# Graph attention with two layer norms: the second norm on ScalarE behind the next attention, and returned states left in PSUM

## What was changed

- The second layer norm: VectorE subtracts, sums and scales the mean, and goes on to the next batch's attention. One period later ScalarE squares each of the 12 tiles with the mean as bias and accumulates, and takes the root (`last_deviation`, after the copies of `adjT` and before `factors`); VectorE computes scale and bias (`last_scale`); ScalarE applies them tile by tile (`last_normalise`, after `factors`). The last batch does this behind its own period.
- The returned states go to two PSUM banks, one in each slot of the ring, in one round; VectorE reads them there, with no copy to SBUF. The next transposes into the ring wait until they are read. The ranking no longer waits for them.
- The residual x is loaded into the gathered tile of the batch once the attention has read it, no longer into the buffer of y; the next gather into that tile waits for the addition. The store of y stands behind the loads of four adjacency tiles in the queue, and the load of the batch after next's x stands behind this store.
- On VectorE, the keys of group 3 are taken before `list_states`, `dense` stands after `split`, the first aggregation sum before `row_scores`, and `return_onehots` after the sums 1 and 2.

```diff
@@ returned states, TensorE
             def return_states(b):
+                pe.wait_ge(adjT_ready, RING_ACT0 + T * min(b.j + 2, B))
...
                 for half, (t0, t1) in enumerate(HALVES):
-                    if half:
-                        pe.wait_ge(returned_ready, 2 * b.j + 1)
                     for t in range(t0, t1):
                         for k in range(3):
-                            pe.matmul(returned_ps[:, t - t0, :], onehot_g[:, t, :], states_upper[:, k, t // 3, :],
+                            pe.matmul(returned[:, half, t - t0, :], onehot_g[:, t, :], states_upper[:, k, t // 3, :],
...
@@ aggregate_and_extract, TensorE
+                pe.wait_ge(returned_read, b.j + 1)
@@ ScalarE
-            def copy_returned(b):
-                for half, (t0, t1) in enumerate(HALVES):
-                    act.wait_ge(returned_ps_ready, 2 * b.j + half + 1)
-                    act.copy(returned[:, t0:t1, :], returned_ps).then_inc(returned_ready, 1)
...
+            def last_deviation(b):
+                act.wait_ge(mean_ready, b.j + 1)
+                for t in range(T):
+                    last = act.activation(sq[:, t, :], centred[:, t, :], ACT.Square, bias=last_stat[:, 0, t:t + 1],
+                                          accum_out=last_stat[:, 1, t:t + 1])
+                last.then_inc(last_squared, 1)
+                act.wait_ge(last_squared, b.j + 1)
+                act.activation(last_stat[:, 2, :], last_stat[:, 1, :], ACT.Sqrt, bias=eps[:, :], scale=1.0 / F
+                               ).then_inc(last_std_ready, 1)
+
+            def last_normalise(b):
+                act.wait_ge(scale_ready, b.j + 1)
+                for t in range(T):
+                    last = act.activation(y[:, t, :], centred[:, t, :], ACT.Identity, scale=last_stat[:, 3, t:t + 1],
+                                          bias=last_stat[:, 4, t:t + 1])
+                last.then_inc(y_ready, 1)
@@ period, ScalarE
                     copy_adjT(next_b, range(EARLY + 3, T))
-                copy_returned(b)
+                if b.j:
+                    last_deviation(batches[b.j - 1])
                 factors(b)
+                if b.j:
+                    last_normalise(batches[b.j - 1])
...
-                root(2 * b.j + 2)
@@ finish, VectorE
-                a = s(dve.tensor_tensor(u, x1[:, :, :], messages, ALU.subtract))
-                s.after(a)
-                normalise(s, 2 * b.j + 2)
-                dve.tensor_tensor(y, y, over_features(stat[:, 3, :]), ALU.mult).then_inc(y_ready, 1)
+                dve.wait_ge(y_stored, Y0 + 48 * b.j)
+                a = s(dve.tensor_tensor(centred, x1[:, :, :], messages, ALU.subtract))
+                s.after(a)
+                a = s(dve.tensor_reduce(last_stat[:, 0, :], centred, X, ALU.add))
+                s.after(a)
+                dve.tensor_scalar(last_stat[:, 0, :], last_stat[:, 0, :], -1.0 / F, None, ALU.mult
+                                  ).then_inc(mean_ready, 1)
+
+            def last_scale(b):
+                s = Steps(dve, last_step, b.j)
+                dve.wait_ge(last_std_ready, b.j + 1)
+                s.after(s(dve.reciprocal(last_stat[:, 3, :], last_stat[:, 2, :])))
+                dve.tensor_tensor(last_stat[:, 4, :], last_stat[:, 0, :], last_stat[:, 3, :], ALU.mult
+                                  ).then_inc(scale_ready, 1)
@@ period, VectorE
                 attend = attend_lists(b)
+                if next_b:
+                    take_keys(next_b, (3,))
                 list_states(b, attend)
                 row_states(b, attend)
                 if next_b:
-                    take_keys(next_b, (3, 4))
+                    take_keys(next_b, (4,))
...
+                if b.j:
+                    last_scale(batches[b.j - 1])
                 merge = merge_tops(b)
...
-                dense(b)
                 agg = Steps(dve, agg_step, STEPS_AGG * b.j)
                 split(b)
+                dense(b)
...
-                    return_onehots(next_b)
                     extract_quarters(next_b, quarters)
+                aggregate(b, (0,))
                 if next_b:
                     row_scores(next_b)
-                aggregate(b, range(0, 3))
+                aggregate(b, (1, 2))
+                if next_b:
+                    return_onehots(next_b)
@@ queue of loads and stores
             def load_residual(b):
-                sp.wait_ge(y_stored, Y0 + 48 * b.j)
-                row_dmas(sp, x, b.j, residual, False, residual_loaded)
+                sp.wait_ge(gathered_read, ATTEND0 + b.j + 1)
+                row_dmas(sp, x, b.j, residual[b.p], False, residual_loaded)
...
-                if b.j:
-                    store_y(batches[b.j - 1])
                 load_residual(b)
                 if after_next:
                     load_adj(after_next, range(4))
+                if b.j:
+                    store_y(batches[b.j - 1])
+                if after_next:
                     load_x(after_next)
```

More of the change, by code:

```diff
@@ L29 @@
 STEPS_KEYS, STEPS_KINDS, STEPS_RANK, STEPS_Q, STEPS_ATTEND, STEPS_MERGE, STEPS_AGG = (
-    6, 14, 4, 5, 18, 18, 8)
+    6, 14, 4, 5, 18, 19, 3)
 STEPS_SPAN, STEPS_DRANK, STEPS_LONG, STEPS_LIST = (
@@ L145, in gat_resnorm_kernel @@
         shared_top = sb("shared_top", [P, HEADS])
-        returned = sb("returned", [P, T, SW])
+        d_transposed = sb("d_transposed", [P, 2 * P])
         returned_top = sb("returned_top", [P, T * HEADS])
@@ L156, in gat_resnorm_kernel @@
         stat = sb("stat", [P, 4, T])
+        last_stat = sb("last_stat", [P, 5, T])
+        eps = sb("eps", [P, 1])
         x1_parts = sb("x1_parts", [P, T, 3, F])
@@ L161, in gat_resnorm_kernel @@
         y = uc
-        residual = uc
+        centred = uc
         inv_degree = sb("inv_degree", [P, T])
@@ L193, in gat_resnorm_kernel @@
         d_weightsT = prod[:, T * P // 2:T * P // 2 + T * P].rearrange("p (t e) -> p t e", t=T)
+        residual = [gathered[p][:, :, :].rearrange("p a c -> p (a c)")[:, 0:T * F].rearrange("p (t f) -> p t f", t=T)
+                    for p in range(2)]
         d_x = u
@@ L199, in gat_resnorm_kernel @@
         d_weights = [[d_flat[p][:, (k + 1) * N:(k + 2) * N] for k in range(2)] for p in range(2)]
-        d_rowT = returned[:, :, :].rearrange("p t w -> p (t w)")[0:F, 0:P]
-        d_selfT = returned[:, :, :].rearrange("p t w -> p (t w)")[:, P:2 * P]
+        d_rowT = d_transposed[0:F, 0:P]
+        d_selfT = d_transposed[:, P:2 * P]
         d_row = sb("d_row", [P, F])
@@ L235, in gat_resnorm_kernel @@
         tops_ps = misc[:, 0:4 * HEADS].rearrange("p (q h) -> p q h", q=4)
-        returned_ps = misc[:, 0:6 * SW].rearrange("p (t w) -> p t w", t=6)
+        returned = ring_flat[:, 0:4:2, 0:T // 2 * SW].rearrange("p b (t w) -> p b t w", w=SW)
         quarter_sum_ps = misc[0:QROWS, 6 * SW:6 * SW + F + HEADS]
@@ L281, in gat_resnorm_kernel @@
         state_step = sem("state_step")
-        returned_ps_ready, returned_ready, factor_in_ready, factor_ready = (
-            sem("returned_ps_ready"), sem("returned_ready"), sem("factor_in_ready"), sem("factor_ready"))
-        residual_loaded = sem("residual_loaded")
+        returned_ps_ready, returned_read, factor_in_ready, factor_ready = (
+            sem("returned_ps_ready"), sem("returned_read"), sem("factor_in_ready"), sem("factor_ready"))
+        residual_loaded, residual_added = sem("residual_loaded"), sem("residual_added")
         var_ready, std_ready = sem("var_ready"), sem("std_ready")
+        mean_ready, last_squared, last_std_ready, last_step, scale_ready = (
+            sem("mean_ready"), sem("last_squared"), sem("last_std_ready"), sem("last_step"), sem("scale_ready"))
+        d_parts_step, d_parts_ready = sem("d_parts_step"), sem("d_parts_ready")
         split_step, parts_ready = sem("split_step"), sem("parts_ready")
@@ L321, in gat_resnorm_kernel @@
         KEY_BANK = (2, 2, 2, 0, 1, 2)
-        starts = ((agg_ps_ready, AGG0), (agg_read, AGG0), (gathered_read, ATTEND0), (parts_ready, ATTEND0),
+        starts = ((agg_ps_ready, AGG0), (agg_read, AGG0), (gathered_read, ATTEND0), (residual_added, ATTEND0), (parts_ready, ATTEND0),
                   (d_out_ready, LONG0), (d_scores_read, LONG0), (weightsT_by_act, LONG0),
@@ L453, in _ @@
                 sp.dma_start(table[p][0:1, :], w_all[F:F + 1, OTHER:SELF]).then_inc(dram_init, 16)
-            sp.wait_ge(cleared, 5)
+            sp.wait_ge(cleared, 4)
             sp.dma_start(dense_x1_dram.rearrange("(p a) f -> p (a f)", p=P),
@@ L508, in _ @@
             pool.memset(sq, 0.0).then_inc(cleared, 1)
-            pool.memset(residual, 0.0).then_inc(cleared, 1)
             pool.memset(gathered[0][:, :, :], 0.0).then_inc(cleared, 1)
@@ L520, in gather_rows @@
                 pool.wait_ge(table_written[b.p], 48 * (b.r + 1))
-                pool.wait_ge(gathered_read, ATTEND0 + b.j - 1)
+                pool.wait_ge(residual_added, ATTEND0 + b.j - 1)
                 for t in range(T):
```

(83 more changed lines are left out.)

## The computation

```python
# graph attention, 4 heads of 16; f_self, f_other, feats are projections of x
scores = f_self @ f_other.T                      # per head
masked = leaky_relu(a * scores, 0.2) / sqrt(16) + where(a == 0, -1e9, 0)
attn = softmax(masked) * (a != 0)
x = layernorm(x + relu(attn @ feats + bias))
# mean over the neighbours
x = layernorm(x + (a / clip(sum(a, axis=2), 1)) @ x)
```

## Where the time went without the edit

| | before |
|---|---|
| time, median of 3 runs | 668.08 us (667.82 to 668.67) |
| the profiled execution's own time, its span | 665.87 us, 664.1 us |
| busy: TensorE matmul / VectorE / ScalarE / GpSimd | 412.9 / 454.7 / 233.7 / 391.9 us |
| share of the chain that ended last: VectorE / TensorE / issue / ScalarE / DMA | 37% / 35% / 11% / 8% / 7% |
| VectorE idle time in front of the aggregation's sums (L1356) | 68.9 us |
| mean granted TensorE clock, share of full speed | 0.804 |

### Its profile

How to read it: one execution, slowest core, us unless ns; L and a number is a source line. 1 busy time by engine, 2 the same in 40 slices (tenths; PEclk the granted TensorE clock), 3 DMA queues, 4 the chain that set the end, 5 groups by cost and what they waited for, 6 DMA issues and landing times.

```text
span 664.1 us, 13364 instructions
## 1 busy us (share of the span) xinstructions
PE 412.9 (62%) x5170; PEld 389.4 (59%) x5170; DVE 454.7 (68%) x1154; ACT 233.7 (35%) x345; POOL 391.9 (59%) x368
## 2 busy tenths in 40 slices
PE   0784754569567676679556956777566955280253
PEld 0674743568557675569546956667556954270252
DVE  8313613886688758884888578865888488859544
ACT  0263432234443345146413534334514651121111
POOL 8047777477727772777557772777187755770000
PEclk9989886788887797579768888779757976696667
DMA  5299398729971798559863997288745871222001
GB/s 165 95 320 335 91 278 211 240 70 248 251 258 41 199 274 210 146 147 223 241 217 88 239 247 250 53 223 245 227 122 147 227 217 29 56 44 51 3 0 24
DMA packets 75650, 112.11 MB, mean 169 GB/s; under 512 B 45796, under 2 KB 57798, under 8 KB 75558
## 3 DMA queue, kind: packets, MB, share of 16 engines
q1 hardware_dynamic: 64550, 87.85, 41.3%
q0 software_dynamic: 11008, 23.05, 18.8%
HBM read 101.26 MB, written 9.61 MB: 167 GB/s over the span
## 4 chain that ended last, share of the span: by engine, by line
DVE 37%; PE 35%; issue 11%; ACT 8%; DMA 7%; DVEq 1%; SPq 0%; ACTq 0%
PE mid L813 15%; DMA adj_in<-in_adj_dram 7%; PE mid L639 6%; PE ring L620 5%; ACT adjT L881 5%; DVE work L1328 2%; DVE work L1330 2%; DVE stat L1332 2%; PE misc L674 2%; DVE stat L1324 2%; DVE work L1305 2%; PE misc L677 2%; DVE onehot_g L1115 2%; DVE prod L1187 2%; PE mid L608 2%
## 5 line engine op out<-in xcount | busy, mean ns | idle before, releaser
L516 POOL DMA_INDIRECT gathered<-table,index x192 | 222.2, 1157 | 154.1 <-DVE index L1044 102.6
L881 ACT CAST adjT<-ring 128x1536 fp8e4<-128x1536 bf16 x96 | 133.2, 1404 | 92.0 <-PE ring L620 46.1
L813 PE MATMUL mid<-x_parts,adjT 128*128 128x192 bf16 (+3 forms) x1152 | 119.5, 266 | 36.9 <-DVE x_parts L1348 34.7
L813 PEld LDWEIGHTS mid<-x_parts,adjT 128*128 128x128 fp8e4 (+3 forms) x1152 | 109.1, 106 | 41.1 <-DVE x_parts L1348 36.1
L639 PE MATMUL mid<-key_mat,adjT 128*128 128x128 f16 (+1 forms) x1248 | 95.4, 234 | 51.2 <-ACT adjT L881 50.4
L516 POOL DMA_INDIRECT gathered<-table,list_index x96 | 105.8, 1102 | 29.2 <-issue 27.1
L620 PE MATMUL ring<-ident_bf,adj_in 128*128 128x128 bf16 (+3 forms) x1152 | 88.9, 235 | 45.0 <-DMA adj_in<-in_adj_dram 22.6
L639 PEld LDWEIGHTS mid<-key_mat,adjT 128*128 128x128 fp8e4 (+1 forms) x1248 | 83.1, 105 | 55.6 <-issue 42.7
L620 PEld LDWEIGHTS ring<-ident_bf,adj_in 128*128 128x128 bf16 (+3 forms) x1152 | 80.7, 110 | 49.4 <-DMA adj_in<-in_adj_dram 24.9
L1356 DVE TENSOR_REDUCE prod<-mid 128x128 f32<-128x384 f32 x48 | 26.0, 554 | 68.9 <-PE mid L813 68.9
L1055 DVE MAX8 keys<-mid 128x8 f32<-128x252 f32 x96 | 36.1, 417 | 53.8 <-PE mid L639 53.2
(11 more groups left out here) (194 smaller groups left out, 689.6 us busy)
## 6 DMA issues: line engine op xcount, KB each, us to landing
adj_in<-in_adj_dram SPq DMA_DIRECT2D x88, 750.0 KB
table<-proj SPq DMA_DIRECT2D x8, 704.0 KB
adj_in<-in_adj_dram SPq DMA_DIRECT2D x8, 468.8 KB
gathered<-table,index POOLq DMA_INDIRECT x192
x_in<-in_x_dram SPq DMA_DIRECT2D x8, 352.0 KB
work<-in_x_dram SPq DMA_DIRECT2D x8, 352.0 KB
out_dram<-work SPq DMA_DIRECT2D x8, 352.0 KB
gathered<-table,list_index POOLq DMA_INDIRECT x96
```

Source lines behind the costliest of these rows:

```text
L516: pool.indirect_dma_start(dst, None, src, bass.IndirectOffsetOnAxis(ap=index, axis=0), bounds_check=last, oob_is_err=False).then_inc(semap ...
L813: last = pe.matmul(mid[0:ROWS[t], g % 2, 256 * (t % 2):256 * (t % 2) + 3 * F], adjT[b.p][0:ROWS[c], c, P * t:P * t + ROWS[t]], x1_upper[0: ...
L881: act.copy(adjT[b.p][:, :, P * t:P * t + ROWS[t]], ring[:, t % 2, :, 0:ROWS[t]], saturate=False).then_inc(adjT_ready, 1)
```

## Measured

Change in run time: -4.2%.

The changed kernel takes 640.16 us (median of 4 runs, 638.28 to 641.12) against 668.10 us (667.82 to 668.67) on the same chip: a ratio of 0.9577, 95% interval 0.9554 to 0.9600. That is 28 us less, half of the 54 that were predicted, and 4 us above the range. The profiled execution took 640.45 us, its span is 638.7.

The account below looks back on a forecast made before the run. The prediction took one chain through VectorE, ScalarE, TensorE and back, once per batch, as the bound, with no engine full. 57 us off at batch ends, 2.7 in the first period, 3 back gave 612; it forecast 614 us, 598 to 636.

Parts of the forecast that it names:

- 8.1 us per batch: Sum of the work taken off the chain at each of seven batch ends, 57 us in all.
- 4.5 for a layer norm: Between last aggregation and next attention: of VectorE's 6.7 us about 2.1 stay, so 4.5 us per batch go.
- 0.9 for keys taken in a wait: VectorE's 1.05 us wait for the exponential is filled with a pair of tiles' keys, 0.9 us per batch.
- 1.1 for two copies of returned states: VectorE's two copies of the returned states, 0.53 us each, go: 1.1 us per batch.
- 1.6 for the test for dense rows: The test ahead of the split on VectorE goes behind it: 1.62 us per batch off the chain.
- the predicted 57: Seven batch ends at 8.1 us each taken off the chain.
- little of them on the chain: ScalarE's 24 activations and two table loads, 9.7 us per batch, fall in its gaps and hardly lengthen the chain.
- may take some of it back: New limits, such as x's load behind the store, later-landing loads and the projection's place, might reduce the gain; no size.
- strongest way to the other side: All 9.7 us of ScalarE's added work fall on the chain in 7 batches: 68 us against 57, about 682; slower 0.05.
- The end of the last batch: Nothing hides the 24 activations there: 7.1 us for VectorE's 4.5, some 3 us more.
- The 2.7 us that the prediction took off the first period: In the first period the change was to save 2.7 us more, beside the seven batch ends.

## Looking back

### Why the gain was half of what was predicted

**The main cause.** The kernel became 28 us faster (668.10 to 640.16 us) instead of 54, because x, the input of the batch after next, came late to TensorE, which projects it in six batches. In the queue of loads and stores its load stands behind the store of y, the result of the second layer norm, as it did before. The change moved the making of y onto ScalarE, behind the attention's factors: in one batch y was ready 25.8 us behind VectorE's final subtraction, where it had been 6.8, and the load went out after 28.6 us, where it had been 16.2. There y was ready at 405.8 us, store and load took 4.1 us to issue, x landed at 412.6, and TensorE, free since 409.2, started its projection then, at half clock. With nothing changed but x loaded ahead of the adjacency tiles and the store (x early, below), the kernel took 617.23 us, inside the predicted range (598 to 636): 23 of the missing 26 us were back, or 21 by the ratios to the kernel before. With x loaded ahead of the store alone, behind four adjacency tiles, it took 624.31 us: most of the gain comes from the store, the rest from the tiles.

**The removed work was priced nearly rightly.** The prediction took 8.1 us per batch off the chain: 4.5 for a layer norm that VectorE no longer does ahead of the attention, 0.9 for keys taken in a wait, 1.1 for two copies of returned states, 1.6 for the test for dense rows. In the trace the way from the final subtraction to the exponential fell from 12.8 us to 6.9, that to the states from 8.9 to 8.5, and that to the merged states from 7.2 to 5.9: 7.6 us, where these terms had 6.5. The 1.6 us of the test showed once x was early: variance to split 2.8 us where it was 4.3. In the changed kernel itself they show in the first batch behind which no x is left to project: from one final subtraction to the next it took 55.8 us where it had taken 65.3. With x early the five full batches took 61.4 to 64.9 us where they had taken 71.2 to 72.6, and the seven batch ends together gave 50.7 us of the predicted 57. These are readings of the traces; no run took one of the four terms back alone.

**The step that failed.** The prediction said that ScalarE's 24 activations fall into gaps and put "little of them on the chain". It named the load of x behind the store as a new limit that "may take some of it back", and gave it no price. What the runs showed in its place: the activations for the most part had room on ScalarE, but the store and the load that wait for the last 12 came too late: TensorE waited 3.1 to 4.0 us for x in five batches and 1.0 in a sixth, and its projection then took 10.5 us instead of 5.6; loading x earlier gave 21 to 23 us back. The price was in reach by an estimate from rows of the kernel before: y ready after 0.3 us for the factors and 12 x 0.3 us, 1.6 us to issue a store as in the kernel before, about as much for a load, and the landing, set against TensorE's next free moment. A gap in ScalarE's own row says nothing of what waits for its result: here a queue carried the wait on to another engine. Twelve more activations per batch, 4 us of ScalarE's time, showed this: 19 us more with x behind the store, 9.6 with x in front, 4.0 of each at the end of the last batch.

**What was not foreseen at all: the clock.** The projection had taken 5.6 us, transposes included, at a granted clock of 1.00. After 3.2 us without a matmul, within which the clock fell, it took 10.5 us at 0.50, the 1.2 GHz level, though TensorE was busy in nearly all of that stretch. The Trainium skill, "TensorE: Matmul & The Clock Gate", Part 1, has two states of the array's clock, 1.2 GHz when idle and 2.4 GHz when busy, and idleness leads to the lower; the fall within the wait agrees. With 14 matmuls whose result nothing reads put into the wait, the projection's matmuls were at full clock again in five of six batches (4.1 us where they took 7.9), although x was as late. That kernel took 633.84 us, only 6 less than the changed one, and the intervals of the two ratios overlap, since TensorE then waited elsewhere. The wait is not all that lowers the clock: with x early and 12 more activations per batch, three projections ran at 0.50 with no wait for x. Why the clock stayed at 0.50 through a busy projection no run shows.

**A second hold-up behind the same cause.** The first layer norm's variance was ready at 415.9 us, but its root came 5.1 us later, since ScalarE has it behind three copies of the projection. By the chain the aggregation would have waited for the projection either way; with x early both holds went (29.6 us of waiting for the root in eight batches became 2.8).

**The rival that fell.** The prediction's strongest way to the other side, 682 us with all of ScalarE's 9.7 us on the chain in every batch, did not come about: with the same work on ScalarE and only the queue reordered the kernel took 624.31 us with x ahead of the store and 617.23 us with x ahead of the tiles too. The squares and both table loads were over (399.6 us) before the factors' input was there (401.5). The table loads took 1.28 us each. The Trainium skill, "ScalarE: Activation LUTs", What ACT_TABLE_LOAD costs, has about 1.28 us for the load itself, and the trace agrees; the drain of about 1.38 us that it adds for each switch does not show here, where the next activation began 0.02 us behind the load (397.97 to 397.99).

**Small terms.** The end of the last batch grew by 4.4 us (6.8 to 11.2), not 3: the 24 activations took 0.34 us each instead of 0.3, and the root and VectorE's scale stand in one line with them. The 2.7 us that the prediction took off the first period did not show: its final subtraction came 1.6 us later in the changed kernel (175.3 for 173.7), and 1.5 earlier with x early (172.2).

**Open.** Behind its projection TensorE stands 3.5 to 5.0 us before its next transposes with x early, as it did in the kernel before (3.1 to 5.0). The transposes wait for ScalarE's last copies of the projection; in one batch these ended 1.2 us after the projection and the transposes began 2.2 us later still, and for that rest the profile names no releaser. The program has the test for dense rows there, and no run took that test away. With x early, 3 us of the distance to 614 remain, less than the spread of that kernel's runs (614.32 to 619.55).

### What to carry to other kernels

When work moves to an idle engine, follow its result and not only its engine: list what waits for it, queue entries too, and what stands behind those in the same queue. Put a load that an engine needs soon ahead of any store that waits for late work. Price a new wait on TensorE twice, as the wait and as the slower clock that may follow it.

### What the hardware showed beside that

The granted clock of 0.50 lasted through 10.6 us in which TensorE was busy for 10.45 with 36 fp32 matmuls and transposes; the same instructions had 1.00 in the kernel before, where they followed the forwarded rows without a longer gap. An activation of 128x64 that accumulates costs hardly more than one that doesn't: the 12 squares with their accumulator reads of 0.19 us took 4.1 us (392.59 to 396.69), the 12 of the normalisation 3.98.
